# Projecting the second attention's values inside the peak stage of the gated MLP

**Profiler page.** How to read it: one execution, slowest core, us unless ns; L and a number is a source line. 1 busy time by engine, 2 the same in 40 slices (tenths; PEclk the granted TensorE clock), 3 DMA queues, 4 the chain that set the end, 5 groups by cost and what they waited for, 6 DMA issues and landing times. The chain is left out here.

```text
span 4120.4 us, 52141 instructions
## 1 busy us (share of the span) xinstructions
PE 3636.3 (88%) x18748; PEld 2539.7 (62%) x18748; DVE 2415.0 (59%) x4380; ACT 1571.0 (38%) x2591; POOL 1534.3 (37%) x1387
## 2 busy tenths in 40 slices
PE   6999999995799998079879999999966999999999
PEld 3444444442588876068645555555534999999998
DVE  4666766664555787866556666766636333333332
ACT  2444444442233675921224343444320332333331
POOL 2656666664211790000023334434325223323331
PEclk8999999996999999589979999999986999999999
DMA  3333333332354673564423343333344233333321
GB/s 121 88 107 99 100 84 101 108 84 79 122 177 175 211 249 121 200 225 163 159 84 82 104 113 102 102 84 106 93 142 148 49 92 95 95 80 89 91 54 26
DMA packets 226225, 474.45 MB, mean 115 GB/s; under 512 B 43184, under 2 KB 61488, under 8 KB 220720
## 3 DMA queue, kind: packets, MB, share of 16 engines
q1 hardware_dynamic: 194224, 378.83, 30.0%
q0 software_dynamic: 17920, 41.95, 5.5%
q10 hardware_dynamic: 13824, 50.34, 3.0%
HBM read 246.04 MB, written 132.12 MB: 92 GB/s over the span
## 5 line engine op out<-in xcount | busy, mean ns | idle before, releaser
L417 ACT ACTIVATE a_probs<-a_pst 128x512 f32<-128x512 f32 (+3 forms) x1024 | 462.2, 503 | 977.0 <-PE a_pst L936 514.8
L673 DVE TENSOR_REDUCE a_negmax<-a_pa 128x2 f32<-128x1024 f32 x256 | 313.8, 1226 | 255.3 <-PE a_pa L919 254.8
L936 PE MATMUL a_pst<-a_q_stack,a_k_stack 97*128 97x512 f32 (+3 forms) x1024 | 375.1, 429 | 27.3 <-issue 14.6
L548 POOL TENSOR_TENSOR a_acc<-a_acc,a_probs 128x512 f32<-128x512 f32 x256 | 321.4, 1288 | 147.4 <-ACT a_probs L417 147.4
L670 DVE CUSTOM_DVE_ANT_0 a_pa<-a_pa,a_mask_row 128x384 f32<-128x384 f32 (+2 forms) x512 | 225.3, 482 | 251.3 <-PE a_pa L919 250.7
L936 PEld LDWEIGHTS a_pst<-a_q_stack,a_k_stack 97*128 97x128 f32 x1024 | 183.4, 193 | 259.0 <-ACT a_probs L417 163.2
L2479 PE MATMUL e_ph<-e_xt_hi,e_w_hi 128*128 128x320 f32 x1024 | 317.3, 310 | 1.5 <-issue 1.5
L2479 PE MATMUL e_ph<-e_xt_lo,e_w_hi 128*128 128x320 f32 x1024 | 317.2, 310 | 0.0
L2479 PE MATMUL e_ph<-e_xt_hi,e_w_lo 128*128 128x320 f32 x1024 | 317.1, 310 | 0.0
L2143 POOL DMA_INDIRECT out<-e_out,e_target_i x80 | 130.0, 1625 | 466.5 <-DVE e_out L2379 319.7
L2401 DVE TENSOR_TENSOR e_g_lo<-e_g,e_g_hi 128x640 fp32r<-128x640 f32 x128 | 106.0, 828 | 332.1 <-ACT e_g_hi L2241 332.1
(11 more groups left out here) (275 smaller groups left out, 9063.7 us busy)
## 6 DMA issues: line engine op xcount, KB each, us to landing
b_raw<-up_raw SPq DMA_DIRECT2D x96, 512.0 KB, 4.1
a_q_stack<-a_qk_hi SPq DMA_DIRECT2D x512, 64.0 KB, 2.0
a_k_stack<-a_qk_hi SPq DMA_DIRECT2D x512, 64.0 KB, 2.0
e_raw<-in_w SPq DMA_DIRECT2D x16, 2048.0 KB, 9.7
gate_raw<-f_out ACTq DMA_DIRECT2D x48, 512.0 KB, 2.6
f_work<-gate_raw SPq DMA_DIRECT2D x96, 256.0 KB, 4.3
up_raw<-f_out ACTq DMA_DIRECT2D x48, 512.0 KB, 4.2
a_ctx_raw<-in_ctx_t SPq DMA_DIRECT2D x16, 1024.0 KB, 7.8
```

The source lines that it names most:

```text
L417: act.activation(probs[:, k % 2, j, 0:(q1 - q0) * P], pst[:, n % NS, q0 * P:q1 * P], ACT.Exp, scale=SCALE).then_inc(s_exp, 1)
L548: pool.tensor_tensor(acc[:, j, :], probs[:, 0, j, :] if k == 1 else acc[:, j, :], probs[:, k % 2, j, :], ALU.add).then_inc(s_add_p, 1)
L673: dve.tensor_reduce(negmax[:, j:j + 2, q:q + 1], pa[:], AX.X, ALU.max).then_inc(s_max, 1)
L936: mm = pe.matmul(out[:, q0 * P:q1 * P], k_stack[0:NR, y % 2, j, k * P:(k + 1) * P], q_stack[0:NR, y % 2, j, q0 * P:q1 * P], start=True, st ...
```

**Old kernel.**

- time, median of 3: 4137.2 us (4131.38 to 4138.76)
- profiled execution, own time: 4122.23 us
- profiled execution, span: 4120.4 us
- TensorE busy: 3636.3 us (88%)
- VectorE busy: 2415.0 us (59%)
- ScalarE busy: 1571.0 us (38%)
- GpSimd busy: 1534.3 us (37%)
- mean granted TensorE clock: 0.936

**Task.**

```python
# gated MLP: every act_qdq needs the largest magnitude of its whole argument
def act_qdq(x):
    scale = jnp.maximum(jnp.max(jnp.abs(x)) / qmax, 1e-12)
    return jnp.clip(jnp.round(x / scale), -qmax - 1.0, qmax) * scale
up = act_qdq(x @ lpbq_dequant(w_up).T)
gate = act_qdq(x @ lpbq_dequant(w_gate).T)
sig = fixed_qdq_u16(jax.nn.sigmoid(gate))
gate = act_qdq(gate * sig)
o = act_qdq(gate * up)          # the peak of silu * up
return o @ lpbq_dequant(w_down).T
# second attention: keys and values come from the context alone
k = apply_rope(proj(ctx, Wk, bk))
v = proj(ctx, Wv, bv)
probs = softmax(where(mask, neg, q @ k^T))
out = (probs @ v) @ Wo.T + bo
```

**Change tried.** The values of the second attention are projected in the first loop of `mlp_back` (TensorE, with ScalarE splitting the context into parts and taking the results out, GpSimd making the low parts), written to DRAM, and loaded by the attention a batch at a time into one of two buffers. Tile m's split stands at pair 6 + 40 m / 31, and ScalarE takes its result one pair later. The value weights stand in the last third of the memory that later holds the down weights. One pair in 3 is signed instead of one in 12. The first attention keeps its own projection. The diff, cut:

```diff
@@ attention
-def attention(nc, layer, x_in, x_out, h_out, hmax_out, ctx_t, w_in, cols, bo_in, gate, consts):
+def attention(nc, layer, x_in, x_out, h_out, hmax_out, ctx_t, v_in, w_in, cols, bo_in, gate, consts):
     rope = masked = layer == 1
+    loaded = v_in is not None
+    NV, NW = (2, 2) if loaded else (1, 3)
...
-        v_sb = sb("v_sb", [P, ST, D])
+        v_sb = sb("v_sb", [P, NV, ST, D])
...
-            if g == 0 and k in (1, 2):
+            if not loaded and g == 0 and k in (1, 2):
                 tiles.append(("v", b * ST + 1 + k))
...
-            if g == 3 and k >= 2 and ahead:
+            if not loaded and g == 3 and k >= 2 and ahead:
                 tiles.append(("v", (b + 1) * ST + k - 2))
...
+            def load_v(b):
+                if b == 1:
+                    sp.wait_ge(s_w_lo[K], 1)
+                if b >= 2:
+                    sp.wait_ge(s_pv, (b - 1) * G * ST)
+                sp.dma_start(v_sb[:, b % 2], v_in[b].rearrange("t p d -> p t d")).then_inc(s_v_in[b % 2], 16)
...
+                    if loaded and g == 1 and 1 <= b < B - 1:
+                        load_v(b + 1)
...
-                    if g == 0:
+                    if loaded and g == 0 and k == 0:
+                        pe.wait_ge(s_v_in[b % 2], (b // 2 + 1) * 16)
+                    if not loaded and g == 0:
                         pe.wait_ge(s_v_out, b * ST + k + 1)
...
-            pe.wait_ge(s_w_lo[2], 1)
-            for t in range(2):
-                project_v(t, nothing)
+            if not loaded:
+                pe.wait_ge(s_w_lo[2], 1)
+                for t in range(2):
+                    project_v(t, nothing)
@@ mlp_back
-        RARE = 12
+        RARE = 3
+        NVT = B * ST
...
+        wv = [w[:, 2 * IT // 3:IT, :] for w in wd]
+        c_raw = x_new[:].rearrange("p t d -> p (t d)").rearrange("p (u d s) -> p u d s", u=2, d=DT)
+        c_hi, c_lo = [w[:].rearrange("p a k t -> p (a k) t").rearrange("p m (d t) -> p m d t", d=DT) for w in (p_hi, p_lo)]
+        pv = pd[:, 1]
...
+        SPLIT = [6 + m * 40 // (NVT - 1) for m in range(NVT)]
+        OUT = [n + 1 for n in SPLIT]
...
+            def load_context(h):
+                if h < 2:
+                    sp.wait_ge(s_wv_lo, 1)
+                else:
+                    sp.wait_ge(s_c_lo, 2 * h - 2)
+                sp.dma_start(c_raw[:, h % 2], ctx_t[h // 2][:, :, h % 2 * 2 * P:(h % 2 + 1) * 2 * P]).then_inc(s_ctx[h % 2], 16)
...
             def load_down(c):
+                if c == 2 * NP // 3:
+                    sp.wait_ge(s_pv, NVT)
...
+            sp.dma_start(x_new[:], wv_in).then_inc(s_wv, 16)
...
+                for h in range(NVT // 2):
+                    if n == (6 + h if h < 2 else SPLIT[2 * h - 3] + 4):
+                        load_context(h)
...
+            def split(m):
+                act.wait_ge(s_ctx[m // 2 % 2], (m // 4 + 1) * 16)
+                if m >= 4:
+                    act.wait_ge(s_pv, m - 3)
+                act.activation(c_hi[:, m % 4], context_tile(m), ACT.Copy).then_inc(s_c_hi, 1)
+
+            def values_out(m):
+                act.wait_ge(s_pv, m + 1)
+                if m >= 2:
+                    act.wait_ge(s_v_store[m % 2], m // 2 * 16)
+                act.activation(v_new[:, m % 2, :], pv[:, m % 4, :], ACT.Copy).then_inc(s_v_new, 1)
+
+            def store_values(m):
+                act.wait_ge(s_v_new, m + 1)
+                act.dma_start(v_out[m // ST, m % ST], v_new[:, m % 2, :]).then_inc(s_v_store[m % 2], 16)
...
             for n in range(NPAIR):
                 for t in range(TAIL):
                     if SIG[t] == n:
                         sigmoid(t)
+                if n == 1:
+                    act.wait_ge(s_wv, 16)
+                    act.activation(wv[0], x_new[:], ACT.Copy).then_inc(s_wv_hi, 1)
+                for m in range(NVT):
+                    if SPLIT[m] == n:
+                        split(m)
                 if not signed(n):
                     silu_magnitude(n)
                     up_magnitude(n)
+                for m in range(NVT):
+                    if OUT[m] == n:
+                        if m:
+                            store_values(m - 1)
+                        values_out(m)
+            store_values(NVT - 1)
...
         @block.gpsimd
         def _(pool):
+            pool.wait_ge(s_wv_hi, 1)
+            pool.tensor_tensor(wv[1], x_new[:], f32(wv[0]), ALU.subtract).then_inc(s_wv_lo, 1)
+            for m in range(NVT):
+                pool.wait_ge(s_c_hi, m + 1)
+                pool.tensor_tensor(c_lo[:, m % 4], context_tile(m), f32(c_hi[:, m % 4]), ALU.subtract).then_inc(s_c_lo, 1)
...
         @block.tensor
         def _(pe):
+            for m in range(NVT):
+                pe.wait_ge(s_c_lo, m + 1)
+                if m == 0:
+                    pe.wait_ge(s_wv_lo, 1)
+                if m >= 4:
+                    pe.wait_ge(s_v_new, m - 3)
+                for d in range(DT):
+                    for p, (l, part) in enumerate(((c_hi, 0), (c_hi, 1), (c_lo, 0))):
+                        mm = pe.matmul(pv[:, m % 4, :], l[:, m % 4, d, :], wv[part][:, d, :],
+                                       start=(d == 0 and p == 0), stop=(d == DT - 1 and p == 2))
+                mm.then_inc(s_pv, 1)
```

More of the change, by code:

```diff
@@ L87, in attention @@
         sem = stage_semaphores(nc, ctx, tag)
-        w_hi = sb("w_hi", [P, 3, DT, D], F32R)
-        w_lo = sb("w_lo", [P, 3, DT, D], F32R)
+        w_hi = sb("w_hi", [P, NW, DT, D], F32R)
+        w_lo = sb("w_lo", [P, NW, DT, D], F32R)
         wo = sb("wo", [P, DT, D])
@@ L187, in attention @@
         s_v_out = sem("s_v_out")
+        s_v_in = [sem("s_v_in0"), sem("s_v_in1")]
         s_stack = [sem("s_stack0"), sem("s_stack1")]
@@ L240, in attention @@
         SWAP = [(i + HD // 2) % HD for i in range(HD)]
-        raw_of = [att[:, 0:DT, :], v_sb[:],
+        raw_of = [att[:, 0:DT, :], v_sb[:, NV - 1],
                   probs[:].rearrange("p a j q -> p (a j q)")[:, 0:DT * D].rearrange("p (d q) -> p d q", d=DT)]
@@ L257, in fillers @@
                 tiles.append(("o", (b - 1) * ST + O_STEPS.index((g, k))))
-            if g == 3 and k >= 2 and ahead:
+            if not loaded and g == 3 and k >= 2 and ahead:
                 tiles.append(("v", (b + 1) * ST + k - 2))
             return tiles
-        order = [("t", t) for t in range(ST)] + [("qk", n) for n in range(4)] + [("v", t) for t in range(2)]
+        order = [("t", t) for t in range(ST)] + [("qk", n) for n in range(4)]
+        if not loaded:
+            order += [("v", t) for t in range(2)]
         for y in range(NY):
@@ L323, in _ @@
             load_x(0)
-            for m in range(3):
+            for m in range(NW):
                 sp.dma_start(raw_of[m], w_in[m]).then_inc(s_w[m], 16)
@@ L334, in _ @@
             to_stack(0)
+            if loaded:
+                load_v(0)
             load_ctx(1)
@@ L337, in _ @@
             maximum_rows(0)
+            if loaded:
+                load_v(1)
             for b in range(B):
@@ L379, in context @@
                     act.wait_ge(s_qk, 2 * b * G)
-                    act.wait_ge(s_v, b * ST)
+                    if not loaded:
+                        act.wait_ge(s_v, b * ST)
                 act.activation(ctx_hi[:, d, :], ctx_raw[:, d, :], ACT.Copy).then_inc(s_ctx_hi, 1)
@@ L406, in values @@
                     act.wait_ge(s_pv, (n // ST * G - 1) * ST + n % ST + 1)
-                act.activation(v_sb[:, n % ST, :], bank("v", n), ACT.Copy).then_inc(s_v_out, 1)
+                act.activation(v_sb[:, 0, n % ST, :], bank("v", n), ACT.Copy).then_inc(s_v_out, 1)
             def exponential(y, k, j):
@@ L453, in _ @@
                 transposed(t)
-            act.wait_ge(s_w[2], 16)
-            act.activation(w_hi[:, 2], raw_of[2], ACT.Copy).then_inc(s_w_hi, 1)
+            if not loaded:
+                act.wait_ge(s_w[2], 16)
+                act.activation(w_hi[:, 2], raw_of[2], ACT.Copy).then_inc(s_w_hi, 1)
             act.wait_ge(s_const, NCONST)
@@ L462, in _ @@
                     turned(n)
-            for t in range(2):
+            for t in range(0 if loaded else 2):
                 values(t)
@@ L472, in evacuate @@
                     sums_out(y - 1)
-                if g == 0 and k in (2, 3):
+                if not loaded and g == 0 and k in (2, 3):
                     values(b * ST + k)
@@ L477, in evacuate @@
                         transposed((b + 1) * ST + t)
-                if g == 3 and k == 3 and b + 1 < B:
+                if not loaded and g == 3 and k == 3 and b + 1 < B:
                     values((b + 1) * ST)
-                if g == 0 and k == 0 and b:
+                if not loaded and g == 0 and k == 0 and b:
                     values(b * ST + 1)
@@ L727, in _ @@
                 transposed_low(t)
-            dve.wait_ge(s_w_hi, 3)
-            dve.tensor_tensor(w_lo[:, 2], raw_of[2], f32(w_hi[:, 2]), ALU.subtract).then_inc(s_w_lo[2], 1)
```

(37 more changed lines are left out.)

**Forecast.** TensorE was taken to bound the second attention and to pace the changed peak stage. From 4137 us, minus 120 (attention) plus 39 (peak stage) gave 4056 us, 8 in 10 between 4015 and 4095 us.

**After the run.** Slower: a run takes 0.72% more time than it did.

The changed kernel took 4165.86 us (median of 5 runs, 4156.85 to 4170.97) against 4134.83 us before (5 runs): a ratio of 1.0072, 95% interval [1.0057, 1.0087]. It is slower by about 31 us; 4056 us had been forecast.

A forecast was written before the change was run, and what follows sets the result against it.

The forecast's parts named there:

- The gain: Second attention: 32 tiles of 12 matmuls at 0.39 us leave TensorE, 150 us; four fifths, 120 us, come back.
- The cost: Peak stage: TensorE paces it with 150 us of new matmuls; it takes 178 us, 39 more than before.
- The wait: Peak stage: ScalarE waits for each tile one pair after its split, so TensorE paces the stage; no separate size given.
- Twelve more signed pairs as a trade between VectorE and ScalarE: Peak stage: they add about 25 us to VectorE and take 26 us off ScalarE, which splits and evacuations fill again.
- The transfers: Transfers grow by 16 MB, which the queues were expected to hold; no time was added for them.
- The way to a slower kernel that was named: Peak stage: waits between tiles keep TensorE at half clock; stage about 320 us, kernel 4200 us; slower given 0.08.

**Why the prediction was wrong.**

**The outcome and its main cause.** The kernel became 31 us slower because the peak stage, which was to take in the projections, grew by 57.4 us (138.9 to 196.3 us), while the attention, which was rid of them, shrank by only 16.2 us (979.9 to 963.7 us). The peak stage's growth is VectorE's: it was busy 166.0 us of the stage, against 110.3 us before, and idle about 30 us both times. Summed by instruction the growth is 25 us for the passes of twelve more signed pairs and 31 us for passes that took longer; cutting GpSimd's subtractions, which run beside them, took back 24 us of this sum.

**The gain: removing the tiles was to take 150 us off TensorE, of which four fifths come back.** This step failed twice. The size was wrong: 0.39 us is the duration of one matmul, but in the trace the next one starts after 0.23 us, so a tile of 12 costs 2.8 us and all 32 about 89 us. A duration of a pipelined instruction isn't its price; the distance of the starts is. The Trainium skill's page "TensorE: Matmul & The Clock Gate" (section "Wait — 56ns, not 53.3ns?") has matmuls of 512 columns start 215.7 ns apart at full clock; the 0.23 us of this trace are close to it.

The share that comes back was wrong too: 16 of 89 us. The forecast named waits that would show, row maxima among them, and kept four fifths all the same. Two of a batch's four steps lost two projections each, 5.6 us. In the last step TensorE then stood for the row maxima, queued behind 2 MB of loads: they landed in up to 8.3 us, with a median of 1.8. They had been late before the change too (up to 7.1 us), but there the projections filled most of the wait. These waits of TensorE grew from 13.2 to 46.6 us over the attention, and the step shrank by 0.4 us. In the first step TensorE's clock was at half (0.50) at first, behind that wait, and it shrank by 2.9 us.

How much each weighs was tried. With the maxima issued ahead of the loads the changed kernel took 4130.4 us, so the slowdown was gone; but the same edit made the kernel before equally faster, 4099.2 us, so mending the queue doesn't bring the forecast gain back. Between these two kernels the projections' removal still shortens the attention by only 27.6 us. By batches that is 3.3 of 11.2 us, and the largest part of what is missing is the clock, 4.3 us: TensorE ran at 0.56 and 0.50 in the first ten microseconds of a batch, where the kernel before with the same order stayed at 1.00, and it was busy for 26.8 of the 27.5 us of the first step. With 168 matmuls put back as dead work into the batches' last steps the clock stayed at 1.00 there and the first step fell from 27.5 to 22.5 us, all of it busy, while the attention took 936.0 us instead of 931.9. The matmuls that were moved away had been keeping the clock up for the step behind them. The Trainium skill's page "TensorE: Matmul & The Clock Gate" (section "What's actually happening") describes such a gate between 1.2 and 2.4 GHz that follows how busy the array has been; the 0.50 and 1.00 of these traces are its two levels.

**The cost: TensorE was to pace the peak stage at 178 us.** The size was low by 18 us and the engine was another. TensorE started later than forecast, 36.8 us into the stage instead of 18, but was busy for only 111.6 us at a mean clock of 0.78; VectorE was busy for 166.0 us. The forecast counted VectorE's twelve more scalings, passes and readouts at the old prices, 25 us, rightly. What it lacked is 31 us of dearer passes: product passes of 1.44 and 1.52 us instead of 1.23, scalings of 1.19 us instead of 0.75, and two other kinds. With most of GpSimd's subtractions cut to a few columns, which leaves most of the low part out of the values, the scalings were back at 0.75 us and VectorE was busy 141.1 us. Sorted by overlap in the changed kernel's trace, 35 product passes with less than 5% of their time beside a GpSimd instruction took 1.23 us in the mean, 26 with 5 to 60% took 1.75 us, and 3 with more took 2.11 us. The Trainium skill's page "SBUF — State Buffer" (section "SBUF: two separate sides") states that GpSimd and VectorE share a pair of ports that one holds for a whole instruction while the other blocks, also where a VectorE instruction has two inputs in SBUF and the GpSimd instruction reads SBUF. The product passes and the subtractions are such instructions, and the trace agrees in that passes off GpSimd kept their 1.23 us.

**The wait: ScalarE was to wait for each tile one pair after its split.** This was read rightly (23.9 us of waits) and priced through the wrong engine: the wait held VectorE, which lives on ScalarE's magnitudes. Cutting GpSimd's work alone brought the stage to 186.7 us; taking the results two pairs later as well brought it to 171.5 us.

**Twelve more signed pairs as a trade between VectorE and ScalarE.** The trade was seen, but not its balance: with every twelfth pair signed in the changed kernel the stage took 188.9 us, 7 us less. The 26 us that ScalarE was relieved of were more than filled again, as the splits and evacuations took 38.4 us (19.6 and 18.8).

**The transfers, which the queues were expected to hold.** They held them only in part: ScalarE stood 11.3 us for stores of earlier results, and 18.2 us where GpSimd's work was cut and results were taken later.

**The way to a slower kernel that was named** (half clock throughout the peak stage, 320 us) did not come: the mean clock of the stage was 0.78. The slower side was reached by other ways, which the forecast had given 8 in 100.

**What stays open.** The second step of a batch lost no projection and yet grew from 27.8 to 29.6 us. In the traces TensorE waits 0.8 us longer there for VectorE's row maxima, and the clock is 0.96 instead of 1.00; with the loads behind the row maxima the clock is back at 1.00 and the step at 28.8 us, with the wait 0.9 us longer than before the change. Why these maxima come later was not tried. Of the peak stage's growth 33 us remain with GpSimd's work cut and results taken late. VectorE is busy 30.6 us longer there than before, of which the signed pairs' passes are 25 us at the old prices, but that the stage would lose these 25 us without them was not shown: taken out in the changed kernel alone, they gave back 7 us, as ScalarE then became the fuller engine (149 us busy).

**What to carry to other kernels.**

Price work to be moved by the distance of its starts, and price its new place on every engine that it touches, and on those that run beside it: here VectorE's passes beside GpSimd's subtractions. Before taking filler work from a step, look at what the step waits for behind it: a small transfer that the next step needs should be issued ahead of bulk loads, which alone brought the kernel before from 4134.8 to 4099.2 us. Work that looks like load on TensorE may be what keeps its clock up for the next step.

**What the hardware showed beyond expectation.**

- A 512-column matmul of 0.39 us starts every 0.23 us at a granted clock of 1.00. In the peak stage at half clock they lasted 0.63 us and started 0.43 us apart.
- Adding 168 matmuls to the attention cost 4 us, no more than equal code differs by from run to run (960.0 to 967.0 us), since the step behind them ran at full instead of half clock.
- VectorE's product passes beside GpSimd rose from 1.23 to as much as 2.11 us in the mean, and GpSimd's subtraction of 128x512 from 1.28 us in the attention before to 1.57 us here.
- A transfer that lands in 1.8 us took 8.3 us behind 2 MB issued just ahead of it by the same engine. The Trainium skill's page "DMA: Bandwidth & Descriptors" (section "Queues, rings and completion order") has each transfer engine take an issuer's descriptors in the order of its ring; the trace agrees.
